# Attention scores of layer 1 by tiles of 32 rows, with the columns of wq and wk reordered by head pairs

## The edit

- The columns of wq and wk are put in another order when the weights are split, so that the first feature tile holds, in four blocks of 32 rows, features 0 to 31 of the even heads, the second those of the odd heads, and the third the last 16 features of all heads, two heads to each block of 32 rows. q and k come out in that order. The biases bq and bk are brought into it by a copy to DRAM and three loads each.
- The scores are products over 32 rows: for each token tile and each of four head pairs, one over the third feature tile for both heads at once (k masked so that each head meets its own 16 rows) and then one over the first and one over the second tile, added in PSUM. A group has 48 such matmuls, 16 that write 128 columns and 32 that write 64.
- The factor 48^-0.5 moves from the VectorE instruction that adds adj into ScalarE's eviction of q. The ten masked copies of k become four tiles: the first two as they are, the third once for each parity of the head.
- Each head pair has a PSUM bank of its own. These four banks are also V's and the output projection's (two), and the second FFN product's (two); attention times V takes a bank of its own for one token tile and one of A for the other. The waits follow the banks.
- The additions of adj of both token tiles come ahead of both maxima and subtractions.

```diff
@@ -75,13 +74,16 @@
     VW = DH0 + 1
     VE = H0 // 2 * VW
     S = H0 * NODES
+    ROWS, WHOLE, PART = 4, 32, DH0 - 32
     with ExitStack() as ctx:
         def sb(name, shape, dt=F32):
             return ctx.enter_context(nc.sbuf_tensor(name, shape, dt))
 
-        bank = [ctx.enter_context(nc.psum_tensor(f"a_bank{i}", [P, 512], F32)) for i in range(8)]
-        A, B, ACC = bank[0:3], bank[3:6], bank[6:8]
-        V_BANK, PV_BANK, S_BANK, OUT_BANK = (B[0], B[1]), (B[2], B[0]), (B[1], B[2]), (B[0], B[1])
+        A = [ctx.enter_context(nc.psum_tensor(f"a_bank{i}", [P, 512], F32)) for i in range(3)]
+        PV_BANK = (ctx.enter_context(nc.psum_tensor("a_bank3", [P, 512], F32)), A[2])
+        s_banks = ctx.enter_context(nc.psum_tensor("a_banks", [P, ROWS, 512], F32))
+        V_BANK = OUT_BANK = (s_banks[:, 0, :], s_banks[:, 1, :])
+        ACC = (s_banks[:, 2, :], s_banks[:, 3, :])
 
         wide = {"wq": D, "wk": D, "wv": D, "wo": D, "w1": F, "w2": D}
         tall = {n: FC if n == "w2" else KT for n in wide}
...
@@ -91,13 +93,13 @@
             W[n] = attn_W[n]
         rows = {n: sb(f"a_{n}", [P, D]) for n in ("bo", "alpha1", "gamma1", "b2", "alpha2", "gamma2")}
         bv = sb("a_bv", [P, D])
-        mask = sb("a_mask", [P, NB0])
-        kbias = sb("a_kbias", [P, NB0])
+        mask = sb("a_mask", [P, 2])
+        bq_scaled = sb("a_bq_scaled", [P, KT])
         bq, bk, b1 = sb("a_bq", [P, KT]), sb("a_bk", [P, KT]), sb("a_b1", [P, FC])
         half, eps_rms, eps_ln = (shared[n] for n in ("half", "eps_rms", "eps_ln"))
 
         sizes = [("x_bo", TILES * D), ("x_res", TILES * D),
-                 ("q", KT * GROUP), ("k_blocks", GB * NB0 * NODES), ("v_nat", TILES * 2 * VE),
+                 ("q", KT * GROUP), ("k", 4 * GROUP), ("spare", 6 * GROUP), ("v_nat", TILES * 2 * VE),
                  ("v_pairs", GB * 2 * VE), ("p", TILES * S), ("pt", TILES * S),
                  ("ctx", TILES * D), ("x1", TILES * D), ("x1_b2", TILES * D), ("silu", 2 * 512),
                  ("z", TILES * D), ("blocks", TILES * D)]
...
@@ -109,7 +111,7 @@
             v[n].rearrange("p (t d) -> p t d", t=TILES) for n in ("x_bo", "x_res", "ctx", "x1", "x1_b2", "z", "blocks"))
         z_blocks = v["p"][:, 0:TILES * D].rearrange("p (t d) -> p t d", t=TILES)
         q = v["q"].rearrange("p (k n) -> p k n", k=KT)
-        k_blocks = v["k_blocks"].rearrange("p (g b n) -> p g b n", g=GB, b=NB0)
+        k_t = v["k"].rearrange("p (b n) -> p b n", b=4)
         v_nat = v["v_nat"].rearrange("p (t c) -> p t c", t=TILES)
         v_by_head = v["v_nat"].rearrange("p (t r h c) -> p t h r c", t=TILES, r=2, c=VW)
         v_pairs = v["v_pairs"].rearrange("p (g c) -> p g c", g=GB)
...
@@ -194,12 +197,20 @@
             else:
                 sp.dma_start(stage(piece), dram.rearrange("(t p) c -> p t c", p=P)[:, t:t + k]).then_inc(loaded, 16)
 
+        def by_head(ap, m, natural):
+
+            if not natural:
+                return ap[:, :, m * P:(m + 1) * P].rearrange("p k (a c) -> p k a c", c=WHOLE if m < 2 else PART)
+            if m < 2:
+                return ap.rearrange("p k (i y) -> p k i y", y=2 * DH0)[:, :, :, m * DH0:m * DH0 + WHOLE]
+            return ap.rearrange("p k (h y) -> p k h y", y=DH0)[:, :, :, WHOLE:DH0]
+
         def halves(piece, s):
             _, _, dst, t, k, _ = piece
             return dst[s][:, t:t + k, :]
 
-        N_EARLY = 3 + 2
-        N_CONST, N_LATE = 4, 5
+        N_EARLY = 2 * KT + 1 + 2
+        N_CONST, N_LATE = 4, 4
         last = {}
 
         def x1t_raw(g):
...
@@ -309,10 +319,19 @@
                     load_piece(sp, piece, next_loaded[i], by_block=i < 3)
 
             load_xt(0)
-            for i in range(WQ + 1):
+            load_piece(sp, pieces[0], w_loaded[0], by_block=False)
+            for name in ("bq", "bk"):
+                sp.dma_start(scratch[name].rearrange("(k p) -> p k", p=P), w[name],
+                             allow_slow_non_contiguous=True).then_inc(bias_placed, 16)
+            for i in range(1, WQ + 1):
                 load_piece(sp, pieces[i], w_loaded[i], by_block=False)
-            for dst, name in ((bq, "bq"), (bk, "bk"), (mask, "mask0")):
-                sp.dma_start(dst[:], w[name]).then_inc(early_loaded, 16)
+            sp.dma_start(shared["ident"][:], w["ident"]).then_inc(early_loaded, 16)
+            sp.wait_ge(bias_placed, 32)
+            for dst, name in ((bq, "bq"), (bk, "bk")):
+                pairs = scratch[name].rearrange("(i y) -> i y", y=2 * DH0)
+                each = scratch[name].rearrange("(h y) -> h y", y=DH0)
+                for m, part in enumerate((pairs[:, 0:WHOLE], pairs[:, DH0:DH0 + WHOLE], each[:, WHOLE:DH0])):
+                    sp.dma_start(dst[:, m:m + 1], part).then_inc(early_loaded, 16)
             load_piece(sp, pieces[WV], w_loaded[WV], by_block=False)
             load_row(bv, "bv", early_loaded)
             load_row(rows["bo"], "bo", early_loaded)
...
@@ -415,6 +434,8 @@
                     elif isinstance(g, int) and g < 4:
 
                         pe.wait_ge(*((k_done, g) if u == 0 else (q_done, 2 * (g - 1) + u)))
+                        if u == 2:
+                            wait(pe, ctx_done, TILES * (g - 1))
                     else:
 
                         pe.wait_ge(silu_done, FP * (g - 3) + 4 + u)
...
@@ -428,12 +449,9 @@
             def values(g, t):
                 if isinstance(g, int) and g == 0:
                     pe.wait_ge(w_lo, WV + 1)
-                elif isinstance(g, int) and g == 1:
-
-                    pe.wait_ge(*((v_done, 1) if t == 0 else (biased, 1)))
                 elif isinstance(g, int) and g < 4:
 
-                    pe.wait_ge(*((ctx_done, TILES * (g - 1)) if t == 0 else (biased, TILES * (g - 1) + 1)))
+                    pe.wait_ge(biased, TILES * g)
                 else:
 
                     pe.wait_ge(y1_done, TILES * (g - 2) + t + 1)
...
@@ -446,14 +464,8 @@
                 pe.wait_ge(pt_done, TILES * g + t + 1)
                 pe.wait_ge(v_swapped[t], 32 * (g + 1))
                 pe.wait_ge(v_kept, TILES * g + t + 1)
-                if t == 0:
-                    pe.wait_ge(biased, TILES * (g + 1))
-                elif new:
-                    pe.wait_ge(v_done, TILES * (g + 1) + 1)
-                    if isinstance(g, int) and g < 3:
-                        wait(pe, y1_done, TILES * g)
-                else:
-                    pe.wait_ge(y1_done, TILES * g)
+                if t == 1:
+                    pe.wait_ge(*((q_done, 2 * (g + 2)) if new else (silu_done, FP * (g - 1))))
                 for h in range(H0 // 2):
                     for s in range(2):
                         n = TILES * t + s
...
@@ -462,21 +474,25 @@
                                       pt[:, t, s * 256 + h * 64:s * 256 + h * 64 + 64], vv, start=True, stop=True, skip_group_check=True)
                 r.then_inc(pv_mm, 1)
 
-            def scores(g, t, back):
-                if t == 0:
-                    pe.wait_ge(q_done, 2 * (g + 1))
-                    pe.wait_ge(k_done, g + 1)
-                    pe.wait_ge(v_done, TILES * (g + 1))
-                elif back:
-                    pe.wait_ge(ctx_done, TILES * (g - 1) + 1)
-                for k in range(KT):
-                    b0, b1_, h = SPAN0[k]
-                    for s in range(2):
-                        n = TILES * t + s
-                        r = pe.matmul(S_BANK[t][64 * s:64 * s + 64, h * NODES:(h + b1_ - b0) * NODES],
-                                      q[:, k, n * NODES:(n + 1) * NODES],
-                                      k_blocks[:, n, b0:b1_, :].rearrange("p b n -> p (b n)"),
-                                      start=k == 0, stop=k == KT - 1, skip_group_check=True)
+            def scores(g):
+
+                pe.wait_ge(q_done, 2 * (g + 1))
+                pe.wait_ge(k_done, g + 1)
+                pe.wait_ge(v_done, TILES * (g + 1))
+                if not isinstance(g, int) or g > 2:
+                    pe.wait_ge(y2_done, TILES * (g - 2))
+                if isinstance(g, int) and 1 < g < 4:
+                    pe.wait_ge(y1_done, TILES * (g - 1))
+                for t in range(TILES):
+                    for m in (2, 0, 1):
+                        for i in range(ROWS):
+                            row = slice(WHOLE * i, WHOLE * i + WHOLE)
+                            for s in range(2):
+                                nodes = slice((TILES * t + s) * NODES, (TILES * t + s + 1) * NODES)
+                                at, n = (P * t, 2) if m == 2 else (P * t + NODES * m, 1)
+                                r = pe.matmul(s_banks[64 * s:64 * s + 64, i, at:at + n * NODES].rearrange("p (e n) -> p e n", e=n),
+                                              q[row, m, nodes], k_t[row, m:m + n, nodes],
+                                              start=m == 2, stop=m < 2, skip_group_check=True)
                 r.then_inc(s_mm, 1)
 
             def attn_out(g, t, new):
...
```

(115 more changed lines are left out.)

## The program it belongs to

```python
def _L0_gnn_ref(x, attn_bias, ...):            # x (128, 64, 384), attn_bias = adj (128, 64, 64)
    scaling = 48 ** (-0.5)
    q, k, v = (split_heads(x @ w + b) for w, b in ((wq, bq), (wk, bk), (wv, bv)))   # 8 heads
    scores = jnp.einsum('bhqd,bhkd->bhqk', q, k) * scaling
    scores = scores + attn_bias[:, None, :, :]
    attn = jax.nn.softmax(scores, axis=-1)
    ctx = jnp.einsum('bhij,bhjd->bhid', attn, v)...
    x = _rmsnorm(x + ctx @ wo + bo, alpha1, gamma1)
    ff = jax.nn.silu(x @ w1 + b1) @ w2 + b2    # 384 -> 1536 -> 384
    return _rmsnorm(x + ff, alpha2, gamma2)
x = _layernorm(x + _L0_gnn_ref(x, adj, ...))
x = _layernorm(x + _L1_gnn_ref(x, adj, adj, ...))   # 12 heads of 32 features
```

## Baseline

| | |
|---|---|
| median of 3 executions | 2001.8 us (2001.61 to 2002.91) |
| the profiled execution's own time | 2003.69 us |
| its span in the trace | 2001.9 us |
| TensorE matmul busy | 1928.2 us, 96% |
| VectorE busy | 1339.1 us, 67% |
| ScalarE busy | 1088.6 us, 54% |
| GpSimd busy | 413.6 us, 21% |
| granted TensorE clock, mean | 0.983 |
| layer `layer0` / second layer | about 0 to 1420 us / 1420 to 2002 us |

### Profiler output for the unedited kernel

How to read it: one execution, slowest core, us unless ns; L and a number is a source line. 1 busy time by engine, 2 the same in 40 slices (tenths; PEclk the granted TensorE clock), 3 DMA queues, 4 the chain that set the end, 5 groups by cost and what they waited for, 6 DMA issues and landing times.

```text
span 2001.9 us, 50636 instructions
## 1 busy us (share of the span) xinstructions
PE 1928.2 (96%) x18496; PEld 1879.4 (94%) x18496; DVE 1339.1 (67%) x2590; ACT 1088.6 (54%) x2326; POOL 413.6 (21%) x555
## 2 busy tenths in 40 slices
PE   6599999999999999999999999999799999999997
PEld 5589999999999999999999999998799999999997
DVE  6547667766667666676676766764566766666765
ACT  4346555565555655556555565544355555555555
POOL 3011212212112121121211312122122221222222
PEclk9699999999999999999999999999899999999999
DMA  7424444443444444434444344344222222222222
GB/s 191 138 79 119 114 120 121 109 121 111 115 126 108 118 115 112 129 107 119 115 108 133 105 121 115 105 121 111 75 76 87 86 80 71 85 84 87 87 79 65
DMA packets 268645, 213.54 MB, mean 107 GB/s; under 512 B 142784, under 2 KB 251072, under 8 KB 268608
## 3 DMA queue, kind: packets, MB, share of 16 engines
q1 hardware_dynamic: 268608, 213.05, 38.7%
HBM read 120.34 MB, written 79.69 MB: 100 GB/s over the span
## 4 chain that ended last, share of the span: by engine, by line
PE 92%; DVE 3%; DMA 2%; SPq 1%; ACT 1%; issue 1%; POOL 0%; ACTq 0%; POOLq 0%; DVEq 0%
PE a_bank L405 59%; PE b_bank L1243 15%; PE b_banks L1243 5%; PE a_bank L476 3%; PE b_bank L1310 2%; PE a_bank L461 2%; PE b_banks L1297 2%; PE b_banks L1287 2%; PE b_bank L1320 1%; SPq L247 1%; DMA a_hid_stage<-in_L_gnn_w 1%; DMA a_work<-x_turned 1%; DMA x_turned<-a_work 0%; DVE xt_lo L792 0%; DVE a_work L875 0%
## 5 line engine op out<-in xcount | busy, mean ns | idle before, releaser
L405 PE MATMUL a_bank<-a_x1t_hi,a_w_hi 128*128 128x256 f32 x1152 | 329.5, 286 | 9.8 <-DVE a_x1t_lo L807 8.3
L405 PE MATMUL a_bank<-a_x1t_lo,a_w_hi 128*128 128x256 f32 x1152 | 326.2, 283 | 0.0
L405 PE MATMUL a_bank<-a_x1t_hi,a_w_lo 128*128 128x256 f32 x1152 | 326.1, 283 | 0.0
L657 ACT ACTIVATE a_work<-a_bank,a_b 128x256 f32<-128x256 f32 x384 | 159.8, 467 | 240.2 <-PE a_bank L405 239.9
L822 DVE TENSOR_TENSOR a_hid_lo<-a_work,a_hid_hi 128x512 fp32r<-128x512 f32 x192 | 130.8, 694 | 195.3 <-ACT a_hid_hi L662 195.3
L405 PE MATMUL a_bank<-a_w_hi,a_hid_hi 128*128 128x384 f32 x768 | 258.3, 336 | 0.0
L405 PE MATMUL a_bank<-a_w_hi,a_hid_lo 128*128 128x384 f32 x768 | 258.2, 336 | 0.0
L405 PE MATMUL a_bank<-a_w_lo,a_hid_hi 128*128 128x384 f32 x768 | 258.1, 336 | 0.0
L405 PEld LDWEIGHTS a_bank<-a_x1t_hi,a_w_hi 128*128 128x128 f32 x1152 | 219.7, 191 | 18.7 <-issue 9.9
L405 PEld LDWEIGHTS a_bank<-a_x1t_lo,a_w_hi 128*128 128x128 f32 x1152 | 222.5, 193 | 0.0
L405 PEld LDWEIGHTS a_bank<-a_x1t_hi,a_w_lo 128*128 128x128 f32 x1152 | 219.3, 190 | 0.0
(11 more groups left out here) (160 smaller groups left out, 5591.4 us busy)
## 6 DMA issues: line engine op xcount, KB each, us to landing
a_work<-in_x SPq DMA_DIRECT2D x64, 384.0 KB, 3.2
p_turned<-a_work SPq DMA_DIRECT2D x256, 64.0 KB, 1.8
a_work<-p_turned SPq DMA_DIRECT2D x32, 512.0 KB, 3.2
xt_raw<-in_xT SPq DMA_DIRECT2D x32, 384.0 KB, 4.0
ctx_turned<-a_work SPq DMA_DIRECT2D x256, 48.0 KB, 1.7
a_work<-ctx_turned SPq DMA_DIRECT2D x32, 384.0 KB, 3.1
x_turned<-a_work SPq DMA_DIRECT2D x256, 48.0 KB, 1.7
a_work<-x_turned SPq DMA_DIRECT2D x32, 384.0 KB, 3.8
```

The source lines that it names most:

```text
L405: r = pe.matmul(out, lhs[a], rhs[b], start=first and n == 0, stop=last and n == 2)
L657: r = act.activation(silu[:, p % 2, s * GROUP:(s + 1) * GROUP], A[p % 3][:, s * GROUP:(s + 1) * GROUP], ACT.Silu, bias=b1[:, m:m + 1])
```

## Timing with the edit

Change in run time: -0.34%.

The changed kernel takes 1996.05 us (median of 8 runs, 1994.07 to 1998.62) against 2002.69 us for the kernel before beside it. The ratio is 0.9966, 95% interval 0.9955 to 0.9977: about a third of a per cent faster, a quarter of the gain that was forecast, and above the forecast range. The profiled execution took 1995.27 us, its span is 1993.5 us.

A forecast was written before the change was run, and what follows sets the result against it. TensorE was taken to bound the first layer. Scores saving 0.8 us in each of 32 groups (26 us) and about 1 us net at the start gave 2001.8 - 26 - 1 = 1975 us, range 1965 to 1986.

The forecast's parts named there:

- TensorE bounds the loop: First layer, 400 to 1300 us: TensorE busy in all 900 us, so each microsecond saved counts 32 times.
- The price of the new scores: A group's scores in the first layer: 1.45 us instead of 2.26, between 1.25 (by instructions) and 1.67 (by columns).
- The new waits on shared banks are met in time: In the loop: V is taken before the scores start, the second FFN product comes three long products after; no cost.
- Everything else on TensorE costs what it cost: Never stated, for TensorE's other matmuls in the loop; the sum counts only the scores, 0.8 x 32 = 26 us.
- The start: Scores of groups 1 and 2 go ahead of the context, up to 2.4 us each; 3 us lost; together about 1 gained.
- The strongest way to slower: Scores: accumulating tiles of different row blocks don't overlap; 3.6 us, 1.35 more a group, 2045 us; slower 0.05.

## Review

### Why the prediction was wrong: the scores gained what was forecast, and two costs took three quarters of it back

The forecast was 1975 us (1965 to 1986) for a kernel that took 2001.8 us; the changed kernel takes 1996.05 us, ratio 0.9966 (0.9955 to 0.9977). The main cause of the small gain: the change makes two small tiles smaller, and this moves the operands of both FFN products (x1t and hid) by 64 bytes in SBUF, where each of their matmuls is slower. With the tiles padded to their old size, and nothing else altered, the changed kernel took 1983.22 us, 12.8 less. The second cause is the round trip of bq and bk through DRAM. With plain loads as well (which leave the biases in their old order, so the result is not usable) it took 1973.66 us, 9.6 less again. That this lies beside the forecast is in part luck, as the last paragraph of this section shows.

- **TensorE bounds the loop: right.** From 400 to 1300 us it is busy in all 900 us in both kernels, at full granted clock. VectorE's busy time fell from 1339 to 1259 us and no part of that could be seen in the step.
- **The price of the new scores: right.** Forecast 1.45 us for a group instead of 2.26; measured 1.39, from the start of the scores to the start of the next matmul. It was priced from the second layer, where 48 matmuls on 32-row tiles are busy for 1.25 us over 3072 columns; from start to next start they take 1.18 us, so the forecast compared a busy time with the 2.26 us of starts. In one measure, 4096 columns here take 1.39 us against 1.18 (busy 1.46 against 1.25): 18% more time for 33% more columns and as many instructions, about halfway between a time per column and a time per instruction, as was taken. The Trainium skill, in "TensorE: Matmul & The Clock Gate", Part 3 on packing small matmuls, says that a weight load overlaps running matmuls only when its row group is another one. The trace agrees as far as the overlap of row tiles goes: in the step shown, the 96 records have a median of 217 ns each and start on average 13 ns apart.
- **The new waits on shared banks are met in time: right.** No idle time appeared in the loop. Attention times V, which got other banks and waits, takes 1.50 us instead of 1.40, at the old addresses too; that is 3 us over 32 groups, which the forecast did not have. Which of the two it is was not tried.
- **Everything else on TensorE costs what it cost: wrong, and the step that failed most.** The forecast never said this, but its sum, what the scores save times 32, rests on it: it put the change in all other matmuls at nothing. The first FFN product went from 12.82 to 12.92 us a step and the second from 12.51 to 12.66, with the same instructions and no wait. The kernel before with nothing but this move of 64 bytes showed 12.93 and 12.68 us and took 2011.98 us, ratio 1.0047 (1.0031 to 1.0063). With only adj, ctxt, x1t and hid and the small tiles behind them moved back, both products recovered, to 12.61 and 12.50 us; with only hid and the small tiles moved back, the second product alone did (12.49, the first 12.90). So what counts is where the tiles stand that TensorE itself reads, not where the large tile stands in which the other engines work. At the old addresses the changed kernel's step is 40.83 us, 1.0 below the 41.83 of before; at the addresses that the change gave it, 41.30.
- **The start: the mechanism was right, the size wrong.** The forecast took a loss of 3 us for the biases' round trip and the split of the weights in three, and about 4 us of gain because the scores of groups 1 and 2 no longer wait for the context. The gain is there: with plain bias loads, 67.4 us pass from the first scores to q and k of the fourth group (69.4 us with the padded tiles as well), against 73.4 before. But the round trip puts the first scores at 28.1 us instead of 20.7, and taking it away brought 7.3 us at the end, or 9.6 with the tiles at their old addresses. The forecast looked at what stands behind the round trip in the queue, the load of wv. The harm is done to wk, the first weight needed: its loads land 10.2 us after issue (median) against 3.8 before, because the scattered copies are issued between them.
- **The strongest way to slower did not happen.** It had row tiles of one accumulation running one after another, 3.6 us for a group's scores. They take 1.39.

The sum, against the forecast of 1975: 9.6 us of bias round trip and 12.8 us of addresses make 22.4, about the 21 us between it and 1996. But of the address effect only 0.25 us a step, 8 us over 32 groups, is the FFN being slower than in the kernel before (12.92 and 12.66 us against 12.82 and 12.51). The rest is a gain that the move takes away and that nobody forecast: at the old addresses the first product takes 12.60 us behind the new scores, 0.22 less than before, which is worth 7 us over 32 groups. Its cause stays open. Without it, and with the round trip gone, the changed kernel would have stayed some 6 us above the forecast (an estimate, 1973.66 + 7), inside its range.

### What to carry to other kernels

In a loop where TensorE is never idle, compare the time of every part of a step, not only of the part that changed: a part whose instructions are the same and whose time moved by a constant nanosecond or two for each matmul points to where its operands stand. When a change resizes a small tile early in the allocation, pad it to its old size first, and then try the operand tiles 64 bytes up and down as a change of its own; here the old addresses were worth 12.8 us, and the change as written 6.6. Keep copies of single elements out of the queue ahead of the first weights, however few bytes they move.

### What the runs showed of the hardware

- **A matmul's pace depends on the SBUF address of its operand beyond alignment.** x1t (moving operand, 256 columns) and hid (stationary, 128 columns) each cost 2 to 3 ns more for each matmul at addresses 64 bytes lower: 12.60 against 12.92 us for 108 matmuls, 12.51 against 12.66 for 72. All addresses in question leave 32 after division by 64; after division by 128 the old ones leave 32 and the new ones 96. The work of VectorE, ScalarE and GpSimd at the same time is not the reason: where all three stand still, the matmuls of the second product start 173.3 ns apart at the old addresses and 176.0 at the new (the DMAs were not told apart). The Trainium skill, in "SBUF — State Buffer", section on operand start alignment, asks for a start at a multiple of the element size; every tile here keeps that, and the pace still differs. What in the address decides it stays open, as only two positions were tried, and the address is not all: the same move costs x1t 0.11 us a step in the kernel before (12.82 to 12.93) and 0.32 in the changed one, and the output projection, whose operand ctxt moved too, went from 3.13 to 3.17 us in the first and stayed at 3.12 in the second. Open, too, is why the first three parts of the first product run 0.22 us faster behind the new scores than behind the old ones at the same addresses.
- **Two copies of 1.5 KB in single elements hold up the loads behind them for microseconds.** The two copies of 384 values each landed 8.0 and 9.7 us after issue, where the plain loads of the same biases took 4.5 and 4.3, and the loads of wk took 10.2 us instead of 3.8. From the timeline of the queue of DMA issues in the changed kernel:

```profile
1.76 0.67 SPq L324 DMA_DIRECT2D bq_by_row<-in_L_gnn_bq  x1
2.48 0.60 SPq L324 DMA_DIRECT2D bk_by_row<-in_L_gnn_bk  x1
3.13 1.08 SPq L198 DMA_DIRECT2D a_work<-in_L_gnn_wk  x2
4.25 0.43 SPq L198 DMA_DIRECT2D a_work<-in_L_gnn_wq  x1
4.73 3.32 SPq L328 DMA_DIRECT2D ident<-in_ident  x1
12.20 1.90 SPq L334 DMA_DIRECT2D a_bq<-bq_by_row  x3
```

  The issue of one plain load (ident) took 3.32 us, where it took 0.49 with plain bias loads. The pause from there to 12.20 us is the program's own: it waits there until both copies have landed. In the kernel with padded tiles that issue took 7.72 us and q and k of the first group started at 18.1 instead of 15.7 us, so the cost of the round trip differed by more than 2 us between these two executions. The Trainium skill, in "DMA: Bandwidth & Descriptors", section on why small descriptors are slow, names a fixed overhead for each packet; the runs agree in direction, with 1168 more packets under 512 bytes in the changed kernel, and don't show how much one packet costs.
- **Row tiles that add up in PSUM still run side by side.** The 48 matmuls of a group, two of which accumulate in each region, were busy for 1.46 us with 4096 columns, against 1.25 us with 3072 in the second layer, where each writes its own region. What the accumulation itself costs, if anything, was not separated from the longer columns.
